# A graph network on one core: maximum passes written out on TensorE, scan operands moved to PSUM, one-hots built by single-input instructions

### What does this kernel compute?

```python
# layer 0, attention (4 heads)
h = (x @ W); e = leaky_relu(a_src[src] + a_dst[dst], 0.2)
m = segment_max(e, dst); e = exp(e - m[dst])
out = segment_sum(e / segment_sum(e, dst)[dst] * h[src], dst)
...
# layer 1, twice: X -> c1 -> c2
msg = x[src] @ W_msg + edge_attr @ W_edge
agg = segment_max(msg, dst)                 # 0 where a node has no edge
c = leaky_relu(agg + x @ W_root + b)
...
# layers 2 and 3: two mean layers and three GCN layers (segment sums), layer norms between
```

### What does the change do?

It does four things. (1) Scales and resets move from SBUF into the PSUM tensor psX; the resets have one buffer instead of two, and ScalarE writes a slot's resets once the scan of the slot before has ended, ahead of copying that scan's rows back. (2) The one-hots of target positions, one VectorE instruction with two inputs for four steps, become eight with one input and a scalar, interleaved with the others. (3) TensorE's maximum passes are written out slot by slot instead of in a hardware loop, and the extra semaphore increments go. (4) One-hots signal once a step instead of nine times a slot, and the four keeps once a slot; TensorE waits for all keeps ahead of the first counting product.

```diff
+    psX = ctx.enter_context(nc.psum_tensor("psX", [P, 1024], F32))
...
-    scales_flat = XTQ[:, SW * K9:2 * SW * K9]
+    scales_flat = psX[:, 0:SW * K9]
...
-    reset_flat = [XTQ[:, SW * K9:SW * K9 + DIM * K9], spread1[:, :]]
+    reset_flat = psX[:, 0:DIM * K9]
...
         def edge_terms(q):
-            with pe.Fori(0, ITERS) as i:
-                for s in range(2):
-                    pe.wait_ge(ea_loaded[s], i * 16 + 16 * (n0 + 1))
-                    pe.sem_inc(turn["pe"], 1)
...
-                    count_steps(m, i, s)
+            for u in range(SLOTS):
+                s = u % 2
+                pe.wait_ge(ea_loaded[s], 16 * (m * ITERS + u // 2 + 1))
+                pe.wait_ge(eterm_used, m * SLOTS + u + 1)
...
+                mm.then_inc(eterm_ready[s], 1)
+                pe.wait_ge(keep_ready, m * SLOTS + u + 1)
+                for j in range(CS):
+                    k = m * HALF + u * CS + j
+                    sums = psM[j % 2][:, 0:CW]
+                    pe.wait_ge(onehot_ready, k + 1)
+                    pe.wait_ge(acc_ready, k + 1)
+                    pe.matmul(sums, LO[:, j, 0, :], RHS[:, j, 0, :], start=True, stop=False)
+                    pe.matmul(sums, LO[:, j, 1, :], RHS[:, j, 1, :], start=False, stop=False)
+                    pe.wait_ge(acc_ready, k + 2)
+                    pe.matmul(sums, KI[:, j, :], ACC[:, (j - 1) % CS, :], start=False, stop=True).then_inc(counted, 1)
...
             for j in range(CS):
-                nc.scalar.activation(KI[:, j, :], ident[:, :], ACT.Copy,
-                                     scale=STEP[:, 4, u * CS + j:u * CS + j + 1]).then_inc(keep_ready, 1)
+                keep = nc.scalar.activation(KI[:, j, :], ident[:, :], ACT.Copy,
+                                            scale=STEP[:, 4, u * CS + j:u * CS + j + 1])
+            keep.then_inc(keep_ready, 1)
...
-            column_resets(0)
-            column_resets(1)
             for u in range(SLOTS):
                 if u:
                     act.wait_ge(scanned, q * SLOTS + u)
+                column_resets(u)
+                if u:
                     rows_back(u - 1)
-                    if u + 1 < SLOTS:
-                        column_resets(u + 1)
                 count_steps(m, u)
...
-                tt(LO, iota16[:, 0:P].unsqueeze(1).unsqueeze(1).broadcast_to([P, CS, 2, P]),
-                   STEP[:, 2:4, u * CS:(u + 1) * CS].rearrange("p a j -> p j a").unsqueeze(3).broadcast_to([P, CS, 2, P]),
-                   ALU.is_equal).then_inc(onehot_ready, 1)
                 for j in range(CS):
+                    column = slice(u * CS + j, u * CS + j + 1)
                     for a in range(2):
-                        ts(RHS[:, j, a, :], iota16[:, :], STEP[:, a, u * CS + j:u * CS + j + 1], None,
-                           ALU.is_equal).then_inc(onehot_ready, 1)
+                        ts(LO[:, j, a, :], iota16[:, 0:P], STEP[:, 2 + a, column], None, ALU.is_equal)
+                        hot = ts(RHS[:, j, a, :], iota16[:, :], STEP[:, a, column], None, ALU.is_equal)
+                    hot.then_inc(onehot_ready, 1)
...
-                nc.vector.tensor_tensor_scan(out=max_flat[b], data0=reset_flat[b], data1=max_flat[b], initial=0.0,
+                nc.vector.tensor_tensor_scan(out=max_flat[b], data0=reset_flat, data1=max_flat[b], initial=0.0,
                                              op0=ALU.add, op1=ALU.max).then_inc(scanned, 1)
```

More of the change, by code:

```diff
@@ L73 @@
 TABLE_ITERS = 13
-HOTS = 1 + 2 * CS
 RING = 4
@@ L178, in build @@
     reset_heads = sb("reset_heads", [P, 2, HEADS, K9])
-    spread1 = sb("spread1", [P, DIM * K9])
     WR = sb("WR", [DIM, 9, 2 * DIM])
@@ L186, in build @@
     rows = sb("rows", [P, 10, DIM])
-    XTQ = sb("XTQ", [P, 2 * SW * K9])
+    XTQ = sb("XTQ", [P, 2 * GB * P])
     XT = XTQ[0:DIM, 0:2 * GB * P].rearrange("k (j m) -> k j m", j=2)
@@ L193, in build @@
     max_flat = [STG[:, 0:DIM * K9], XTQ[:, 0:DIM * K9]]
-    scales_flat = XTQ[:, SW * K9:2 * SW * K9]
+    scales_flat = psX[:, 0:SW * K9]
     scales = scales_flat.rearrange("p (c k) -> p c k", k=K9)
-    reset_flat = [XTQ[:, SW * K9:SW * K9 + DIM * K9], spread1[:, :]]
-    reset_cols = [v.rearrange("p (c k) -> p c k", k=K9) for v in reset_flat]
+    reset_flat = psX[:, 0:DIM * K9]
+    reset_cols = reset_flat.rearrange("p (c k) -> p c k", k=K9)
     most_all = sb("most_all", [P, 1])
@@ L264, in build @@
     SHIFT = SEL16[:, 0:4 * P].bitcast(F32).rearrange("p (a m) -> p a m", a=2)
-    psX = ctx.enter_context(nc.psum_tensor("psX", [P, 1024], F32))
     psO = ctx.enter_context(nc.psum_tensor("psO", [P, 2048], F32))
@@ L686, in edge_terms @@
         def edge_terms(q):
             m = MAX_PASSES.index(q)
-            n0 = m * ITERS
             pe.wait_ge(out_used, out_group_base({1: MAX1, 2: MAX2}[q], "carry") + 1)
-            with pe.Fori(0, ITERS) as i:
-                for s in range(2):
-                    pe.wait_ge(ea_loaded[s], i * 16 + 16 * (n0 + 1))
[L694 to L701, removed]
-                    count_steps(m, i, s)
+            for u in range(SLOTS):
+                s = u % 2
+                pe.wait_ge(ea_loaded[s], 16 * (m * ITERS + u // 2 + 1))
+                pe.wait_ge(eterm_used, m * SLOTS + u + 1)
+                for k in range(S):
+                    mm = pe.matmul(ETERM[:, s, k // 4, (k % 4) * DIM:(k % 4 + 1) * DIM], EA[:, s, k, :],
+                                   WE[:, m, :], start=True, stop=True)
+                mm.then_inc(eterm_ready[s], 1)
[9 more added lines that the diff above has]
+                    pe.matmul(sums, KI[:, j, :], ACC[:, (j - 1) % CS, :], start=False, stop=True).then_inc(counted, 1)
@@ L963, in column_resets @@
             def column_resets(u):
-                nc.scalar.copy(reset_cols[u % 2][:, :, 1:K9],
+                nc.scalar.copy(reset_cols[:, :, 1:K9],
                                reset[:, u * S:(u + 1) * S].unsqueeze(1).broadcast_to([P, DIM, S])).then_inc(resets_ready, 1)
@@ L1425, in running_pass @@
                 nc.vector.memset(ACC, 0.0).then_inc(acc_zeroed, 1)
-            for b in range(2):
-                link(nc.vector.memset(reset_cols[b][:, :, 0:1], -BIG))
+            link(nc.vector.memset(reset_cols[:, :, 0:1], -BIG))
             link(nc.vector.memset(max_cols[1][:, :, S:K9], 0.0))
```

### What did one profiled run look like?

The page is one execution under the profiler, slowest core; times in us unless marked ns, Lnnn a source line. Parts: engine busy times, 40 slices in busy tenths (PEclk is TensorE's granted clock), DMA queues, the critical chain, the costliest instruction groups (busy, mean ns, idle before and its releaser), DMA issues.

```text
span 8855.7 us, 100400 instructions
## 1 busy us (share of the span) xinstructions
PE 4917.2 (56%) x25358; PEld 3276.8 (37%) x25358; DVE 4770.1 (54%) x8842; ACT 2769.1 (31%) x4849; POOL 5441.1 (61%) x5030
## 2 busy tenths in 40 slices
PE   1110000000026777777776676777767669999999
PEld 1000000000013333333333333333333369999998
DVE  4654444444475666666665566666666577332234
ACT  0222222222214545455454444545445400000000
POOL 6877777777735777777777777777777720000000
PEclk6555555555556555555555655555555589999999
DMA  4222222222203444444443344444444445766766
GB/s 135 77 82 74 76 74 74 76 74 74 76 27 111 123 122 122 123 121 123 121 124 108 111 123 121 123 122 122 122 121 123 124 150 214 259 217 236 252 222 238
DMA packets 604972, 1132.46 MB, mean 128 GB/s; under 512 B 165186, under 2 KB 372437, under 8 KB 604328
## 3 DMA queue, kind: packets, MB, share of 16 engines
q1 hardware_dynamic: 407622, 678.22, 23.3%
q0 software_dynamic: 159184, 251.10, 11.6%
q10 hardware_dynamic: 37906, 200.73, 5.8%
HBM read 716.84 MB, written 412.70 MB: 128 GB/s over the span
## 4 chain that ended last, share of the span: by engine, by line
POOL 59%; PE 19%; issue 17%; DVE 3%; DMA 0%; ACT 0%; DVEq 0%; POOLq 0%; SPq 0%; ACTq 0%
POOL CG L467 57%; PE psB L722 6%; PE psA L722 6%; PE psX L722 5%; PE psO L654 2%; POOL ad_starts L441 1%; POOL EG L491 1%; PE psX L645 1%; PE psO L782 0%; DVE stat L1126 0%; DVE stat L1130 0%; DVE ARENA L1148 0%; DVE X L1128 0%; DVE EG L1129 0%; DMA ARENA<-ad_starts 0%
## 5 line engine op out<-in xcount | busy, mean ns | idle before, releaser
L467 POOL DMA_INDIRECT CG<-table,BUF x4704 | 5078.5, 1080 | 1615.4 <-issue 1433.0
L699 PE MATMUL psO<-WE,BUF 32*128 32x96 f32 x6272 | 1174.2, 360 | 96.7 <-issue 81.2
L699 PEld LDWEIGHTS psO<-WE,BUF 32*128 32x128 f32 x6272 | 1100.2, 268 | 223.6 <-issue 223.6
L765 PE MATMUL psA<-ident,F 128*100 128x128 f32 x1 | 0.5, 452 | 1995.0 <-DVEq L1350 1995.0
L678 PE MATMUL psA<-BUF 128*128 128x392 bf16 x784 | 382.4, 488 | 981.9 <-DVE BUF L1440 981.9
L454 POOL CAST CG<-EG x35 | 26.0, 742 | 1315.5 <-DVEq L1121 1315.5
L1440 DVE TENSOR_SCALAR BUF<-iota,EG 128x392 bf16<-128x392 f16 x3136 | 792.0, 321 | 0.0
L765 PEld LDWEIGHTS psA<-ident,F 128*100 128x100 f32 x1 | 0.2, 162 | 1995.4 <-DVEq L1350 1995.4
L1449 DVE TENSOR_TENSOR XTQ<-CG,psO 128x768 f32<-128x768 f32 x196 | 288.2, 1471 | 777.1 <-DMA CG<-table,BUF 777.1
L1449 DVE TENSOR_TENSOR STG<-CG,psO 128x768 f32<-128x768 f32 x196 | 290.7, 1483 | 768.3 <-DMA CG<-table,BUF 768.2
L1375 DVE TENSOR_TENSOR terms<-CG,ARENA 128x32 f32<-128x32 f32 x196 | 46.3, 236 | 1137.9 <-DMA CG<-table,BUF 1137.9
(11 more groups left out here) (278 smaller groups left out, 8335.2 us busy)
## 6 DMA issues: line engine op xcount, KB each, us to landing
BUF<-counts SPq DMA_DIRECT2D x245, 784.0 KB, 5.8
BUF<-counts ACTq DMA_DIRECT2D x245, 784.0 KB, 6.3
counts<-BUF SPq DMA_DIRECT2D x1572, 98.0 KB, 1.8
hist<-CG SPq DMA_DIRECT2D x392, 384.0 KB, 3.0
hist<-CG SPq DMA_DIRECT2D x196, 416.0 KB, 2.3
CG<-table,BUF POOLq DMA_INDIRECT x4704
BUF<-in_edge_attr SPq DMA_DIRECT2D x392, 128.0 KB
table<-TB SPq DMA_DIRECT2D x14, 336.0 KB, 2.6
```

What stands on the lines that cost most here:

```text
L467: pool.indirect_dma_start(out=rows_in[:, r, k, :], out_offset=None, in_=tab, in_offset=bass.IndirectOffsetOnAxis(ap=SRC[:, u * S + k:u * S ...
L699: mm = pe.matmul(ETERM[:, s, k // 4, (k % 4) * DIM:(k % 4 + 1) * DIM], EA[:, s, k, :], WE[:, n0 // ITERS, :], start=True, stop=True)
```

### What were the times without the change?

| what | value |
|---|---|
| time, median of 3 runs | 8855.29 us (8852.18 to 8860.24) |
| profiled execution: its own time, its span | 8857.59 us, 8855.7 us |
| busy: POOL, PE, DVE, ACT | 61%, 56%, 54%, 31% |
| chain that ended last | POOL 59%, PE 19%, issue 17%, DVE 3% |
| granted TensorE clock, mean | 0.627 |
| row gathers (line 467) | 4,704 |
| ScalarE per maximum slot: rows back (L968), a keep (L916), a sum taken out (L921) | 1,564 ns, 390 ns, 485 ns |
| resets (L964), addition (L1449), wide one-hot (L1435) | 0.83 us, 1.47 to 1.48 us, 1.20 us |

### Faster or slower?

The kernel now needs 4.1% less time.

The changed kernel took 8489.07 us (median; 8486.16 to 8496.16, 8 runs), the kernel before 8856.27 us beside it: ratio 0.9587, 95% interval 0.9576 to 0.9597. That is 367 us faster, by a mechanism that was forecast, but 144 us short of the forecast and 29 us outside its range.

A forecast was written before the change was run, and what follows sets the result against it. The prediction took GpSimd's row gathers to set the pace in all three gather passes. Gains of 310 us in maximum slots and 204 us in attention slots, with TensorE's part at nothing, gave 8,345 us, range 8,270 to 8,460.

The forecast's parts named there:

- the TensorE part: TensorE's written-out passes and fewer signals: act on engines that wait inside the slot, so worth nothing directly.
- 0.79 us from each of 392 maximum slots: Maximum passes: the gather meeting the scan falls from 1.73 to 0.94 us, a gain of 310 us.
- the hold-up should not just move there: Maximum slots: the wide one-hot comparison after the scan, made single-input, should not hold gathers instead; no size given.
- 1.04 us from each of 196 attention slots: Attention pass: the gather beside the scan falls from 1.98 to 0.94 us, a gain of 204 us.
- keeps its small stretch: Attention pass: VectorE's two-operand work other than the scan goes on stretching gathers as before; no gain counted.
- The threat that was named: ScalarE then TensorE in series, some 9.2 us; slower only if maximum slots grow to about 11.9 us; slower 0.02.

### Why the prediction got the cause right and the size wrong

The main cause: GpSimd's gathers are the pace of the three gather passes, and a VectorE instruction with two SBUF operands holds a gather up until it is over. With one operand of the scans in PSUM that hold-up goes: the 4,704 gathers took 364 us less in all, of the 367 us by which the kernel became faster. With only this undone, and everything else of the change kept, the kernel took 1.0043 of the time before; with it, 0.9587. The Trainium skill (SBUF — State Buffer, Who interferes with whom) has this rule: a VectorE instruction with two SBUF inputs contends with a GpSimd instruction that reads SBUF. The trace agrees: the gather beside the maximum scan went from 1.73 to 0.94 us.

- That the TensorE part (written-out passes, fewer signals) is worth nothing directly was right: with the scans' operand back in SBUF, it and the new one-hots together were 0.4% slower than the kernel before.
- The forecast took 0.79 us from each of 392 maximum slots, 310 us; 239 us came. The scan's hold-up went in full (327 us over the two passes), but the step from single-input one-hots to "the hold-up should not just move there" was only mostly true: a maximum slot's gathers still lose 0.23 us, in the one-hots, a term that the forecast put at nothing. Leaving out either half of them took that to 0.04 us or less and saved 75 to 81 us of gather time. Before, there were eight single-input one-hots behind a scan that held a gather, and they cost 0.02 us or less; sixteen in the same place, with the scan's operand back in SBUF, cost 0.08 us, and sixteen behind the PSUM scan 0.23 us. So doubling their number costs something, and more once no scan fixes where the gathers fall; the freed gathers alone do not explain it, since eight then cost 0.025 or 0.04 us. The wide comparison was harmless only by its place: before, it ended 0.06 us or so after the next gather had started; put back beside PSUM scans, it stretched its gather to 1.66 us and the kernel rose to 0.9788 of the time before. So turning it into single-input instructions was needed, as the forecast said.
- The forecast took 1.04 us from each of 196 attention slots, 204 us, and said that the pass's other two-operand work "keeps its small stretch"; 124.5 us came. This step failed: the product ahead of the scan, a VectorE instruction with two SBUF operands, held its gather for 0.42 us before and holds it for 0.845 us now (slots 40 to 195; over all 196 it is 0.44 and 0.80 us, 70 us in all). The shorter slot brought the store of scanned rows from 1.12 us to 0.09 us ahead of the slot's last gather; that gather's rows then came to VectorE 2.90 instead of 2.45 us after its issue, and the product, later against GpSimd's beat, held the next gather longer. Shown twice: with the store held back until later gathers had landed, the hold-up was 0.465 us and the time fell by 1.08% of the kernel before; with the product's second operand in PSUM, it vanished, slots took 10.0 us, and the time fell by 1.85%.
- The two shortfalls, 71 and 80 us, are the 144 us of the miss, bar a few. Both are hold-ups by VectorE instructions other than the scans, which the forecast put at nothing or at their old size.
- The threat that was named, ScalarE and TensorE in series taking 9.2 us of a slot, never bound: inside the passes GpSimd waited for no other engine, and with one width of one-hots left out the maximum slots ran at 10.0 us with that series still in them.

### What carries over to other kernels?

Where GpSimd's indirect DMAs set the pace, look for gathers that end a fixed time after a VectorE instruction, and give that instruction one PSUM operand or a single input. Then go through every other VectorE instruction of the loop, because a hold-up that is taken away shifts the later gathers onto what they used to miss: a row that shows an instruction to be harmless counts only for the place among the gathers that it was read in. The same holds for DMAs of other queues, whose place against the last gather of a slot moves when the slot shrinks.

### What did the runs show of the hardware?

With few exceptions, a long VectorE instruction with two SBUF operands held a gather if it was already running when the gather started and ran on for 0.28 us or more. A gather that had started 0.12 us before the product (1508.95 in the kernel before) or 0.26 us before a scan took 0.94 us, and so did those beside which an instruction ended within 0.18 us of their start. A held gather ends 0.75 us after the instruction (1.73, 1.98 and 1.31 us long in three places), or 0.82 us after it where the one-hots follow (1.66 us long). A store on a hardware queue delayed the rows of a gather on GpSimd's queue by 0.4 to 0.45 us when both were issued within 0.1 us (2.90 us from issue to VectorE's start, against 2.46 and 2.51 us with the store earlier or later). And sixteen single-input comparisons, 128 and 392 wide in turn, cost the gathers 0.23 us a slot, though eight of either width cost 0.04 us or less; slot by slot either two gathers were about 0.25 us longer, or some one-hots were and the gathers hardly. The same page of the Trainium skill (SBUF — State Buffer, Who interferes with whom) counts single-input tensor-scalar instructions among those that, in their two-port modes, can take the shared ports from GpSimd; the 0.23 us agrees with that only in part, since eight of one width hardly did.
